# GRU cell over gathered graph nodes: operands at multiples of 512 bytes, gate weights in alternating lines of 64 bytes

## The diff under test

The small tiles that are not multiples of 512 bytes are taken together, or moved behind the operands of TensorE, so that operand tiles start at multiples of 512 bytes. `w_high` and `w_low` become parts of one tile `w_split` of [part, n, two blocks, 256 floats]. In each block of 256 floats (1024 bytes) the last 192 are used. The 384 columns of a weight are cut into 24 lines of 16 floats (64 bytes): even lines go to the first block, odd lines to the second. A pass reads them in the order of the columns, so its reads alternate between two addresses 1024 bytes apart. The two splits of the weights write by the same pattern. What is computed, and in which order, stays.

```diff
+LINE = 16
+        lane = sbuf("lane", [128, 1], i32)
+        limit = sbuf("limit", [128, 1])
+        rates = sbuf("rates", [128, 1])
+        near_index = sbuf("near_index", [128, BODY // ROW_SLOTS, 2 * ROW_SLOTS], i32)
+
         w_tab_sb = sbuf("w_tab_sb", [HIDDEN, LINEAR])
         w_tab_high = sbuf("w_tab_high", [HIDDEN, LINEAR], f32r)
         w_tab_low = sbuf("w_tab_low", [HIDDEN, LINEAR], f32r)
+        w_all = sbuf("w_all", [HIDDEN, 2, GATES * HIDDEN])
+        w_split = sbuf("w_split", [HIDDEN, 2, 2, 2, 256], f32r)
+        x_high = sbuf("x_high", [HIDDEN, X_SLOTS, 4, 128], f32r)
+        x_low = sbuf("x_low", [HIDDEN, X_SLOTS, 4, 128], f32r)
+        emb_high = sbuf("emb_high", [HIDDEN, 2, TABLE_TILE], f32r)
+        emb_low = sbuf("emb_low", [HIDDEN, 2, TABLE_TILE], f32r)
+
         bias_tab = sbuf("bias_tab", [128, LINEAR])
...
-        rates = sbuf("rates", [128, 1])
         spread = sbuf("spread", [128, 2, 128])
-        w_all = sbuf("w_all", [HIDDEN, 2, GATES * HIDDEN])
-        w_high = sbuf("w_high", [HIDDEN, 2, GATES * HIDDEN], f32r)
-        w_low = sbuf("w_low", [HIDDEN, 2, GATES * HIDDEN], f32r)
-
-        item = sbuf("item", [128, COLUMNS], i32)
-        lane = sbuf("lane", [128, 1], i32)
-        limit = sbuf("limit", [128, 1])
-        wrapped = sbuf("wrapped", [128, COLUMNS])
-        clamped = sbuf("clamped", [128, COLUMNS])
-        index = sbuf("index", [128, COLUMNS], i32)
-        near_index = sbuf("near_index", [128, BODY // ROW_SLOTS, 2 * ROW_SLOTS], i32)
-
         ident = sbuf("ident", [128, 128])
         emb_rows = sbuf("emb_rows", [128, TABLE_SLOTS, 2, HIDDEN])
-        emb_high = sbuf("emb_high", [HIDDEN, 2, TABLE_TILE], f32r)
-        emb_low = sbuf("emb_low", [HIDDEN, 2, TABLE_TILE], f32r)
-
         rows = sbuf("rows", [128, ROW_SLOTS, 2, ROW])
-        adj = sbuf("adj", [128, ADJ_SLOTS, 2, 3, BLOCK])
-        x_high = sbuf("x_high", [HIDDEN, X_SLOTS, 4, 128], f32r)
-        x_low = sbuf("x_low", [HIDDEN, X_SLOTS, 4, 128], f32r)
         rz = sbuf("rz", [128, TAIL_SLOTS, 2, 2 * HIDDEN])
...
+        item = sbuf("item", [128, COLUMNS], i32)
+        wrapped = sbuf("wrapped", [128, COLUMNS])
+        clamped = sbuf("clamped", [128, COLUMNS])
+        index = sbuf("index", [128, COLUMNS], i32)
+        adj = sbuf("adj", [128, ADJ_SLOTS, 2, 3, BLOCK])
+
+        def in_lines(columns):
+            return columns.rearrange("p (l b c) -> p l b c", b=2, c=LINE)
+
+        def w_part(part, n):
+            return w_split[:, part, n, :, 256 - GATES * HIDDEN // 2:].rearrange("p b (l c) -> p l b c", c=LINE)
+
+        def w_high(n):
+            return w_part(0, n)
+
+        def w_low(n):
+            return w_part(1, n)
...
-                        last = nc.tensor.matmul(pair[:, q * BANK:q * BANK + GATES * HIDDEN], w_high[:, 0, 0:128],
-                                                w_high[:, 0, :], start=True, stop=True)
+                        last = nc.tensor.matmul(pair[:, q * BANK:q * BANK + GATES * HIDDEN], w_split[:, 0, 0, 1, 128:256],
+                                                w_high(0), start=True, stop=True)
...
-                                                x[:, x_slot, 2 * n + q, 0:HALF], w[:, n, :],
+                                                x[:, x_slot, 2 * n + q, 0:HALF], w(n),
...
-                            nc.scalar.activation(w_high[:, n, :], w_all[:, n, :], ACT.Copy).then_inc(w_high_ready, 1)
+                            nc.scalar.activation(w_high(n), in_lines(w_all[:, n, :]), ACT.Copy)\
+                                .then_inc(w_high_ready, 1)
...
-                    nc.vector.tensor_tensor(w_low[:, n, :], w_all[:, n, :], w_high[:, n, :].bitcast(f32),
+                    nc.vector.tensor_tensor(w_low(n), in_lines(w_all[:, n, :]), w_high(n).bitcast(f32),
                                             ALU.subtract).then_inc(w_low_ready, 1)
```

## The program it belongs to

```python
hidden = emb[items]                                       # items (2048, 50), emb (12501, 128)
input_in  = A[:, :, :n] @ (hidden @ w_in.T  + b_in)  + b_iah    # A (2048, 50, 100), n = 50
input_out = A[:, :, n:] @ (hidden @ w_out.T + b_out) + b_oah
inputs = concatenate([input_in, input_out], axis=2)
gi = inputs @ w_ih.T + b_ih                               # w_ih (384, 256)
gh = hidden @ w_hh.T + b_hh                               # w_hh (384, 128)
i_r, i_i, i_n = split(gi, 3, axis=2)
h_r, h_i, h_n = split(gh, 3, axis=2)
resetgate, inputgate = sigmoid(i_r + h_r), sigmoid(i_i + h_i)
newgate = tanh(i_n + resetgate * h_n)
hidden = newgate + inputgate * (hidden - newgate)
```

## The kernel as it stood

| | |
|---|---|
| time, median of 3 | 1418.73 us (1417.87 to 1419.0) |
| profiled execution, its own time / its span | 1417.8 us / 1416.0 us |
| busy: TensorE, VectorE, ScalarE, GpSimd | 1395.9, 1121.5, 1008.6, 845.5 us |
| chain that ended last | TensorE 96% (gate passes 60%, aggregation 29%, table stage 6%), DMA 2%, VectorE 1% |
| gate passes, line 405 | 3 x 1640, 594.1 + 555.1 + 551.5 us busy |
| aggregation, line 388 | x 3280, 486.7 us busy |
| longest wait of TensorE | 5.3 us, once, for a gather |
| moved by DMA | 473.62 MB, mean 334 GB/s |

### Profiler output for the unedited kernel

How to read it: one execution, slowest core, us unless ns; L and a number is a source line. 1 busy time by engine, 2 the same in 40 slices (tenths; PEclk the granted TensorE clock), 3 DMA queues, 4 the chain that set the end, 5 groups by cost and what they waited for, 6 DMA issues and landing times.

```text
span 1416.0 us, 29688 instructions
## 1 busy us (share of the span) xinstructions
PE 1395.9 (99%) x8968; PEld 1392.1 (98%) x8968; DVE 1121.5 (79%) x2014; ACT 1008.6 (71%) x2157; POOL 845.5 (60%) x863
## 2 busy tenths in 40 slices
PE   8998999999999999999999999999999999999998
PEld 8998999999999999999999999999999999999998
DVE  7995877877877877877877877877877877877877
ACT  3333777777777777777777777777777777777776
POOL 4002776666666666666666666666666666666660
PEclk9999999999999999999999999999999999999999
DMA  9998999999999999999999999999999999999993
GB/s 336 413 407 324 349 372 346 334 340 338 332 338 335 337 328 333 336 333 337 338 337 339 331 338 326 337 339 329 337 337 334 336 329 332 342 332 330 339 341 108
DMA packets 166951, 473.62 MB, mean 334 GB/s; under 512 B 31232, under 2 KB 81984, under 8 KB 166912
## 3 DMA queue, kind: packets, MB, share of 16 engines
q0 software_dynamic: 65296, 320.31, 65.9%
q1 hardware_dynamic: 93856, 113.04, 24.7%
q10 hardware_dynamic: 7760, 39.78, 6.9%
HBM read 380.73 MB, written 92.27 MB: 334 GB/s over the span
## 4 chain that ended last, share of the span: by engine, by line
PE 96%; DMA 2%; DVE 1%; issue 0%; SPq 0%; ACT 0%; ACTq 0%; POOL 0%; DVEq 0%; POOLq 0%
PE gate_ps L405 60%; PE agg_ps L388 29%; PE gate_ps L339 5%; DMA emb_rows<-emb 1%; PE agg_ps L326 1%; DMA table<-rows 1%; DMA bias_tab<-b_tab 0%; DMA rows<-table,near_index 0%; DVE rows L549 0%; DVE diff L616 0%; DVE result L622 0%; SPq L220 0%; DVE clamped L581 0%; SPq L214 0%; DVE new L597 0%
## 5 line engine op out<-in xcount | busy, mean ns | idle before, releaser
L297 POOL DMA_INDIRECT rows<-table,near_index x812 | 823.6, 1014 | 501.0 <-issue 215.6
L405 PE MATMUL gate_ps<-w_high,x_high 128*125 128x384 f32 x1640 | 594.1, 362 | 1.1 <-ACT gate_ps L480 1.1
L405 PE MATMUL gate_ps<-w_high,x_low 128*125 128x384 f32 x1640 | 555.1, 338 | 0.0
L405 PE MATMUL gate_ps<-w_low,x_high 128*125 128x384 f32 x1640 | 551.5, 336 | 0.0
L388 PE MATMUL agg_ps<-adj,rows 125*128 125x150 f32 x3280 | 486.7, 291 | 5.3 <-DMA rows<-table,near_index 5.3
L388 PEld LDWEIGHTS agg_ps<-adj,rows 125*128 125x128 f32 x3280 | 464.4, 189 | 5.7 <-DMA rows<-table,near_index 5.6
L472 ACT ACTIVATE x_high<-agg_ps 128x500 fp32r<-128x500 f32 x410 | 243.9, 595 | 171.7 <-PE agg_ps L388 169.2
L490 ACT ACTIVATE rz<-gate_ps 125x512 f32<-125x512 f32 x410 | 244.7, 597 | 146.0 <-PE gate_ps L405 144.8
L597 DVE TENSOR_TENSOR new<-rz,rows 125x256 f32<-125x256 f32 x410 | 174.9, 427 | 193.0 <-ACT rz L490 183.0
L589 DVE TENSOR_TENSOR x_low<-agg_ps,x_high 128x500 fp32r<-128x500 f32 x410 | 279.1, 681 | 52.4 <-ACT x_high L472 11.9
L405 PEld LDWEIGHTS gate_ps<-w_high,x_high 128*125 128x125 f32 x1640 | 305.3, 186 | 1.4 <-DVE x_low L589 1.4
(11 more groups left out here) (41 smaller groups left out, 441.1 us busy)
## 6 DMA issues: line engine op xcount, KB each, us to landing
out<-result SPq DMA_DIRECT2D x205, 256.0 KB
adj<-adjacency SPq DMA_DIRECT2D x548, 75.0 KB
table<-rows ACTq DMA_DIRECT2D x49, 768.0 KB, 7.5
rows<-table,near_index POOLq DMA_INDIRECT x812, 6.5
adj<-adjacency SPq DMA_DIRECT2D x274, 37.5 KB
emb_rows<-emb SPq DMA_DIRECT2D x49, 128.0 KB, 7.4
item<-items POOLq DMA_DIRECT2D x1, 432.0 KB, 6.1
w_all<-w_ih ACTq DMA_DIRECT2D x1, 384.0 KB, 4.6
```

What stands on the lines that cost most here:

```text
L297: pool.indirect_dma_start(out=rows[:, slot, q, :], out_offset=None, in_=table, in_offset=bass.IndirectOffsetOnAxis(ap=near_index[:, part, ...
L405: last = nc.tensor.matmul(pair[0:HALF, q * BANK:q * BANK + GATES * HIDDEN], x[:, x_slot, 2 * n + q, 0:HALF], w[:, n, :], start=False, stop ...
```

## Expected

The prediction took TensorE alone to bound the body, and expected about a third of 13 ns a pass to go, 5 ns x 4920 = 24 us, with nothing from the table stage: 1395 us, range 1352 to 1425 us.

## Timing with the edit

Run time went up by 1.7%.

The kernel got slower: 1443.18 us (1442.56 to 1443.72) against 1418.58 us (1417.87 to 1419.24), a ratio of 1.0171 with a 95% interval of 1.0161 to 1.0181, or 24.6 us. That is 1.7%, far outside the scatter of the runs.

What follows compares the result with a forecast made beforehand.

Steps and rivals of the forecast that it cites:

- TensorE alone bounds the body: Body: TensorE is busy for all of both 400 us stretches, VectorE 79%, ScalarE 76%; speeding up those two gains nothing.
- a pass carries about 13 ns that do not grow with its columns: Gate passes: 0.174 us for 384 columns against 0.147 us for 320 leaves about 13 ns a pass independent of columns.
- these 13 ns are the load of the next stationary operand getting in the way of the moving read: Gate passes: reading the next weights hinders the moving read; removing all 13 ns gains at most 64 us, to 1355 us.
- alternating between two regions 1024 bytes apart: Gate passes: a weight read may slip in beside the moving read, saving 5 ns x 4920 = 24 us; faster had chance 0.52.
- The rival that nothing changes: Gate passes: the 13 ns are a cost of each instruction whatever its addresses, so 1418 us; chance 0.32.
- The way to a slower kernel that the prediction named: Gate passes: each jump between 24 pieces holds the read 0.42 ns, 10 ns a pass, 49 us, 1468 us; slower had 0.16.
- the table stage gains nothing: Table stage, passes of 320 columns: the layout of its weights isn't changed, so no gain was counted.

## Review

### Why the prediction was wrong

The main cause of the outcome is the order in which a gate pass reads its 384 weight columns. Read as 24 lines of 16 floats by turns from two blocks, a pass takes 180.0 ns from start to start instead of 175.0 ns when it reads them in one run, and 5.0 ns x 12 passes x 410 groups = 24.6 us, the whole difference between 1418.58 and 1443.18 us. The 5.0 ns are read from the starts of the passes in the traces of both kernels. With the lines alone, at the old addresses, the kernel took 1446.07 us; with the even addresses alone, and the weights in one run, 1418.82 us.

- **That TensorE alone bounds the body, so that faster operands of other engines are worth nothing: right.** It is busy for 400 of 400 us at 2.4 GHz before and after. With all tiles at multiples of 512 bytes and the weights in one run the time was that of the kernel before within 0.1%.
- **That a pass carries about 13 ns that do not grow with its columns: the sum is right, but it rests on starts rounded to 10 ns.** It took 0.174 us for 384 columns and 0.147 us for 320. The means over many passes are 175.0 and about 146.8 ns: 28 ns for 64 columns, by which line only about 6 ns would not grow with the columns. Counted at one column in each cycle of 2.4 GHz, which is an assumption, the columns make 160.0 and 133.3 ns, and 15.0 and about 13.5 ns remain. So no run here shows one fixed part of 13 ns. The Trainium skill, in "TensorE: Matmul & The Clock Gate", section "Wait — 56ns, not 53.3ns?", gives about 2.5 ns above N / 2.4 GHz for back-to-back bf16 matmuls; an estimate from it for 384 columns would be 162.5 ns, and the fp32r passes of this trace take 175.0 ns, so here the measurement decides.
- **That these 13 ns are the load of the next stationary operand getting in the way of the moving read: this step failed.** With 32 instead of 125 stationary columns a pass with one run still took 173.6 ns, only 1.4 ns less, although the record of the load itself fell from 187 to 108 ns. What the rest of a pass is made of stays open.
- **That alternating between two regions 1024 bytes apart lets the two reads pass each other and gives back 5 ns: wrong in sign.** It cost 5.0 ns. With 64 and with 32 stationary columns the 24 lines still took 179.9 ns, so the cost does not shrink with that load either, and it was the same with the lines 768 bytes apart (1444.4 us). The forecast of 1395 us followed from this step, with a gain of 5 ns a pass for which no row gave a size, and its range ended at 1425 us. That the loss is also 5 ns is chance.
- **The rival that nothing changes, with the 13 ns a cost of each instruction whatever its addresses: half right.** The places of the tiles were worth nothing (1418.82 us with them alone). But the pattern moved the pass of 384 columns both ways, from 169.9 to 184.5 ns, so those ns are no fixed cost of the instruction.
- **The way to a slower kernel that the prediction named, a cycle for each jump, 10 ns a pass and 1468 us: the place and the direction were right, the reason and the size not.** The loss was half of that, and it isn't the jump that costs: runs of 16 floats that overlap by one float, without any jump to another line, also cost 5.0 ns, while eight runs of 48 floats from two blocks 768 bytes apart cost nothing. Four runs of 96 floats cost 2.8 ns a pass, and that kernel took 1431.75 us.
- **That the table stage gains nothing: right,** though its tiles did move to multiples of 512 bytes. Its passes keep 0.146 to 0.147 us.

What stays open is why a given pattern costs what it does. The pitch does not rise with the number of runs: 12 runs of 32 floats and 24 of 16 cost about 5 ns, 48 of 8 in lines 9.5 ns, but 16 overlapping runs of 24 floats were 2.1 ns faster than one run, and 96 overlapping runs of 4 floats 5.3 ns faster (these read 369 and 289 different floats instead of 384). Runs of 16, 32 and 96 floats cost within 0.5 ns the same with jumps as overlapping, so there the addresses did not count; runs of 48 cost 0.0 and 2.1 ns and runs of 8 cost 9.5 and 4.6 ns. The two forms differ both in their addresses and in the number of nested steps of the pattern, and no run here separates these. The Trainium skill, in "SBUF — State Buffer", section "Specifications (TRN2)", states 16-byte lines of which at least two hits are needed for full bandwidth, with a penalty at each cross to a new line. A run of 16 floats covers four such lines wholly at even addresses, and one run of 384 crosses no fewer of them; by that rule alone the two should be equal, and here they differ by 5.0 ns.

### What to carry to other kernels

Where TensorE runs back to back with no wait, the number to watch is the distance between the starts of its matmuls; a change to the pattern of its moving operand is multiplied by every pass (here 4920), and a layout that is only argued should be measured in a few groups first. Keep a float32r moving operand in one run unless its pattern has been measured, and do not count on a gain from moving its operands to multiples of 512 bytes: here they lay 96 and 160 bytes past one, and the move changed nothing (ratio 1.000, 0.9991 to 1.001). To compare many patterns, let one kernel change its pattern every few groups and read each pitch from the trace: for most patterns the mean of a group was steady to 0.3 ns. Look at the single groups too, since one late group of 33 moved a mean by 0.9 ns.

### What the runs showed of the hardware

- A float32r pass of 384 columns took from 169.9 to 184.5 ns on average by nothing but the pattern by which it read its moving operand, at a granted clock of 1.00 (2.4 GHz).
- One run of 384 floats is not the fastest order: overlapping runs of 24 floats took 173.1 ns and of 4 floats 169.9 ns, against 175.0 to 175.2 ns. They read some columns twice and so fewer different ones.
- Single passes that read one run took 169 to 180 ns from start to start, depending on their place in the group, and a shift of all tiles moved most of them, but their mean stayed at 175.0 ns with either placement. With lines of 16 floats they took 178 to 182 ns in the changed kernel, five in six of them 179 to 181 ns.
- With a quarter of the stationary columns (32 instead of 125) a pass became 1.4 ns faster with one run and 0.2 ns with 24, while the record of one load of the stationary operand fell from 187 to 108 ns. The loads ran under the passes: 187 ns is more than the 175 ns from pass to pass.
